# A cross-attention and FFN kernel: GpSimd no longer waits for the split probabilities before it subtracts the low parts of the next batch's norm

## What was changed

The wait for the fourth `lo_of_p` of the batch is taken out. GpSimd's order of work and its other waits stay: each `lo_of_xn` still waits for ScalarE's high part of its chunk.

```diff
--- before.py
+++ after.py
@@ -804,9 +804,6 @@
                     lo_of_sum(b - 1, S4, whole_S4, HI_S4)
                 if not first and not last:
                     q_dot_bk_of(b + 1, next_slot)
-
-
-                    pool.wait_ge(pT_lo_set, count(b, NT - 1))
                     for c in range(NT):
                         lo_of_xn(b + 1, c)
                 if last:
```

## The program it belongs to

```python
def _L0_xattn_ref(query, key, value, Wq, bq, Wk, bk, Wv, bv):
    q = jnp.einsum('bnd,ed->bne', query, Wq) + bq
    k = jnp.einsum('bnd,ed->bne', key, Wk) + bk
    v = jnp.einsum('bnd,ed->bne', value, Wv) + bv
    scores = jnp.einsum('bqd,bkd->bqk', q, k)
    attn = jax.nn.softmax(scores, axis=-1)
    return jnp.einsum('bqk,bkd->bqd', attn, v)

def _L0_ffn_ref(hidden_states, W, b, lora_down, lora_up, down_aux, up_aux):
    lilora_weight = up_aux @ (lora_up @ (lora_down @ down_aux))
    base = jnp.einsum('bsi,oi->bso', hidden_states, W) + b
    delta = jnp.einsum('bsi,oi->bso', hidden_states, lilora_weight)
    return base + delta

x = x + _L0_xattn_ref(_layernorm(x), ctx, ctx, Wq, bq, Wk, bk, Wv, bv)
x = x + _L0_ffn_ref(_layernorm(x), W, b, lora_down, lora_up, down_aux, up_aux)
```

## The kernel as it stood

| | |
|---|---|
| time, median of 3 runs | 1748.71 us (1748.69 to 1749.32) |
| the profiled execution | 1749.4 us, span 1747.5 us |
| busy: TensorE, VectorE, GpSimd, ScalarE | 1742.6, 1387.2, 1177.6, 797.8 us |
| granted TensorE clock | 1.00 of full speed |
| chain that ended last: share of TensorE | 96% |
| TensorE's waits, all of them | 1.1, 0.4, 0.3 and 0.2 us, once each |
| GpSimd's wait ahead of `lo_of_xn` (released by `lo_of_p`) | 157.0 us in 30 times |
| first output product of one batch: its chunks begin | 809.03, 809.73, 810.42, 811.10 us |

### One profiled run, no edit

One profiled execution on the slowest core, in us unless ns is written; L12 is line 12 of the kernel. 1 busy time (PEld: TensorE's weight loads), 2 busy tenths in 40 slices (PEclk: granted clock), 3 DMA queues, 4 the chain that ended last, 5 costly groups with the idle time before them and its releaser, 6 DMA issues.

```text
span 1747.5 us, 28952 instructions
## 1 busy us (share of the span) xinstructions
PE 1742.6 (100%) x8930; PEld 1494.2 (86%) x8930; DVE 1387.2 (79%) x2738; ACT 797.8 (46%) x1407; POOL 1177.6 (67%) x1205
## 2 busy tenths in 40 slices
PE   9999999999999999999999999999999999999999
PEld 7888888888888888888888888888888888888888
DVE  8887887787877778878788777888787887887855
ACT  5644544444444445444444444454444544444432
POOL 5966667667766677676667766776666667667754
PEclk9999999999999999999999999999999999999999
DMA  7355544555545555455544555554555545455532
GB/s 249 73 126 131 107 104 122 127 132 107 107 118 125 124 125 107 110 123 125 136 97 107 125 123 128 121 98 120 123 124 133 105 103 125 124 132 106 107 78 73
DMA packets 843490, 206.55 MB, mean 118 GB/s; under 512 B 790862, under 2 KB 791118, under 8 KB 843364
## 3 DMA queue, kind: packets, MB, share of 16 engines
q1 hardware_dynamic: 777604, 196.28, 47.6%
q10 hardware_dynamic: 65760, 8.66, 2.9%
HBM read 73.75 MB, written 33.55 MB: 61 GB/s over the span
## 4 chain that ended last, share of the span: by engine, by line
PE 96%; POOL 1%; DVE 1%; ACT 1%; DMA 1%; issue 0%; SPq 0%; POOLq 0%; DVEq 0%; ACTq 0%
PE bank_gv L1213 13%; PE bank_gv L1214 13%; PE bank_gv L1215 13%; PE bank_af L1213 7%; PE bank_af L1214 7%; PE bank_af L1215 7%; PE bank_s L1214 6%; PE bank_s L1213 6%; PE bank_s L1215 6%; PE bank_s L1233 6%; PE bank_s L1232 6%; PE bank_s L1230 6%; DMA rows_blocks<-in_wkT 1%; POOL rows_blocks L759 0%; POOL wf_lo L741 0%
## 5 line engine op out<-in xcount | busy, mean ns | idle before, releaser
L682 POOL TENSOR_TENSOR xnT_lo<-xnT_lo,xnT_hi 128x512 fp32r<-128x512 f32 x124 | 155.9, 1288 | 157.0 <-DVE gT_lo L829 157.0
L481 ACT ACTIVATE row<-x_sb,offset,rstd 128x512 f32<-128x512 f32 x128 | 104.2, 814 | 300.2 <-POOL offset L703 300.1
L882 DVE TENSOR_TENSOR x_sb<-bank_s,x_sb 128x512 f32<-128x512 f32 x217 | 147.0, 689 | 96.1 <-PE bank_s L1233 94.8
L1213 PE MATMUL bank_gv<-xnT_hi,m_hi 128*128 128x512 f32 x512 | 199.8, 390 | 0.3 <-POOL xnT_lo L682 0.3
L1213 PE MATMUL bank_gv<-wv_hi,ctx_hi 128*128 128x512 f32 x512 | 199.6, 390 | 0.2 <-POOL wv_lo L677 0.2
L1213 PE MATMUL bank_af<-v_hi,gT_hi 128*128 128x512 f32 x512 | 199.7, 390 | 0.0
L1214 PE MATMUL bank_af<-v_lo,gT_hi 128*128 128x512 f32 x512 | 199.6, 390 | 0.0
L1213 PE MATMUL bank_s<-ctx_hi,gT_hi 128*128 128x512 f32 x512 | 199.3, 389 | 0.0
L1214 PE MATMUL bank_gv<-xnT_lo,m_hi 128*128 128x512 f32 x512 | 199.2, 389 | 0.0
L1215 PE MATMUL bank_gv<-wv_hi,ctx_lo 128*128 128x512 f32 x512 | 199.2, 389 | 0.0
L1214 PE MATMUL bank_gv<-wv_lo,ctx_hi 128*128 128x512 f32 x512 | 199.2, 389 | 0.0
(11 more groups left out here) (177 smaller groups left out, 4691.3 us busy)
## 6 DMA issues: line engine op xcount, KB each, us to landing
x_sb<-in_x SPq DMA_DIRECT2D x128, 256.0 KB, 3.3
ctx_raw<-in_ctxT SPq DMA_DIRECT2D x32, 1024.0 KB, 5.6
out<-x_sb SPq DMA_DIRECT2D x127, 256.0 KB, 2.3
xnT_lo<-xn_blocks SPq DMA_DIRECT2D x496, 64.0 KB, 2.1
x1T_lo<-rows_blocks SPq DMA_DIRECT2D x496, 64.0 KB, 2.1
gT_lo<-rows_blocks SPq DMA_DIRECT2D x372, 64.0 KB, 2.1
gT_lo<-rows_blocks ACTq DMA_DIRECT2D x124, 64.0 KB, 2.2
x_sb<-in_wq SPq DMA_DIRECT2D x4, 256.0 KB, 4.8
```

The costliest lines, as they stand in the source:

```text
L481: act.activation(row[:, j % 2, :], x_sb[:, slot, j, :], ACT.Identity, bias=offset1[:, j:j + 1], scale=rstd1[:, j:j + 1]).then_inc(xn1_set, 1)
L682: pool.tensor_tensor(xnT_lo[:, c, :], full(xnT_lo[:, c, :]), full(xnT_hi[:, c, :]), ALU.subtract).then_inc(xnT_lo_set, 1)
L882: dve.tensor_tensor(y, halves(bank_), y, ALU.add).then_inc(f_taken, 1)
L1213: pe.matmul(bank_[:, :], l_hi, r_hi, start=(c == 0), stop=False)
```

## Timing with the edit

The edit cost 1.5% of the run time.

The changed kernel took 1774.79 us (median, 1774.52 to 1774.96) against 1748.86 us, four runs of each: a ratio of 1.0147 (95% interval 1.0135 to 1.0159), slower by 25.9 us. The profiled execution has a span of 1772.7 us against 1747.5 us, at the same granted clock of 1.0 of full speed.

The account below looks back on a forecast made before the run. TensorE was taken to bound the kernel, so ending GpSimd's wait gains nothing; turns between GpSimd's and VectorE's subtractions stall TensorE 0.93 us in each of thirty batches, 28 us. Forecast 1777 us, within 1748 to 1784.

Parts of the forecast that it names:

- No gain from ending GpSimd's wait: GpSimd's 5.24 us wait per batch costs nothing, as TensorE bounds the kernel with waits of 2.0 us in 1747.5.
- The two kinds of subtraction exclude each other by whole operations: GpSimd's 5.02 us of subtractions from 804.4 overlap VectorE's split-probability subtractions from 806.96; two-SBUF-operand operations exclude each other.
- They take turns, even when VectorE's are issued back to back: GpSimd's and VectorE's overlapping subtractions alternate, VectorE's first ending at 807.6, GpSimd's third at 808.85, VectorE's fourth at 811.9.
- VectorE kept its turn: Rival: VectorE's four back-to-back subtractions end by 810.8, ahead of 811.10; no stall, 1748.7 us; within 0.2% given 0.27.
- Which operation comes too late: In the output product, VectorE's third (811.3 against 810.42), or its second (810.65 against 809.73) if GpSimd goes first.
- main sum: One batch's turns with VectorE first after GpSimd's first two end at about 806.95; TensorE stalls 0.9 us at chunk three.
- The stall: TensorE's wait in the output product: 0.93 us in each of thirty batches, 28 us in all.

## Review

### Why the prediction held, and which term was off

The main cause of the 25.9 us: with the wait gone, GpSimd's four subtractions run beside VectorE's four subtractions of the split probabilities, and two of VectorE's in each batch are held until an operation of GpSimd is over. In the batch read here they take 1.75 and 1.78 us instead of 0.68 (1.66 to 1.75 and 1.78 over all 30); the second ends too late for the attention output's second chunk, and TensorE, which had no slack, loses 0.85 us in each of 30 batches. With the same overlap but VectorE's first operand in PSUM instead of SBUF, each of VectorE's four took 0.68 us and the time was 1749.4 us, that of the kernel before.

- **No gain from ending GpSimd's wait.** Right. The wait's 157 us left GpSimd's timeline, and its next wait, for the statistics, grew from 166.0 to 333.6 us. TensorE was the limit, and its waits summed to 2.0 us.
- **The two kinds of subtraction exclude each other by whole operations.** Right; it was read from one pair of another kind in the trace before, where VectorE took 1.80 us beside GpSimd. The Trainium skill names the pair in "SBUF — State Buffer", section "Who interferes with whom": a VectorE instruction with two SBUF inputs contends with a GpSimd instruction that reads SBUF. The trace agrees: 1.75 us with two SBUF operands beside GpSimd, 0.68 us with one in SBUF and one in PSUM.
- **They take turns, even when VectorE's are issued back to back.** Right, but the least founded step: the trace before had no such series, and the prediction said so. In the kernel after, the first two of VectorE's lose a turn each, with GpSimd's fourth let in between them. With GpSimd released after VectorE's first, it was the third and fourth (1.79 and 1.77 us) and the time was 1771.7 us. Had VectorE kept its turn, that kernel would have lost nothing; had both shared bandwidth, three would have been slow.
- **Which operation comes too late.** Half right. The prediction reckoned two orders, with TensorE held at the third chunk if VectorE has the first turn and at the second if GpSimd has it, both at 0.9 us, and took the first for its main sum. It was the second, in all 30 batches: in the one read here GpSimd's third subtraction began at 817.48 and VectorE's first at 817.57. The rows before pointed there. The sum's 806.95 for the end of GpSimd's first two starts them at 804.44, when ScalarE's fourth high part is ready. GpSimd's first subtraction needs only the first high part, so it can start when GpSimd is free, at 804.37, and its third at 804.37 + 2.51 = 806.88, ahead of VectorE's 806.96. That the time came out near all the same is luck in this step: both orders happened to give the same stall.
- **The stall.** The term was 0.93 us a batch, slightly above the 0.88 and 0.92 that its own times give; 0.85 was measured (a gap of 0.74 us and 0.11 until the matmuls are back in step), 0.86 by the times. Two errors partly cancel. VectorE's second was to end 1.62 us after the output product's start and ended 1.38 us after it (819.25 + 1.78 = 821.03 against 819.65), 0.24 earlier. Left out of the sum were the 0.06 us from there until TensorE starts and the 0.11 us until it is back in step. Hence 1777 us forecast and 1774.8 us measured.
- **A single lost turn is free.** With three of GpSimd's four subtractions ahead of VectorE and the fourth behind a wait, VectorE's first took 1.73 us and the kernel 1748.8 us; with GpSimd released after VectorE's second, the fourth took 1.79 us and the kernel 1749.2 us. The first low part is ready 1.4 us before its use, and the slack grows along the chunks, as VectorE makes one each 0.60 us and TensorE takes one each 0.69: 1.49 us at the second, 1.65 at the fourth (worked out from the profile before). One turn costs about 1.1 us and fits. Two cost 2.17 (1.07 + 1.10 in the kernel after), which is 0.68 too much at the second chunk; at the fourth it is about 0.5, which is why the kernel with GpSimd released after VectorE's first lost only 22.4 us.

### What to carry to other kernels

A wait that holds an engine off the critical path may be what keeps it out of the way of one whose results the bottleneck takes up: before it goes, list what would then overlap, and for each VectorE operation with two SBUF operands that would run beside GpSimd's subtractions count the wait for one operation of GpSimd (here about 1.1 us). Compare the sum with the slack to the first use, chunk by chunk, as the loss begins only where that is used up. If the overlap is wanted, release the engine part of the way through (after VectorE's second operation here, at no loss and no gain) or let one operand come from PSUM, where the value is there. Not tried: the program has TensorE wait ahead of each chunk, though only the chunk's third matmul, 0.46 us later, reads that low part.

### What the runs showed of the hardware

In these runs a series of operations issued back to back does not keep its turn on either side. Where VectorE's series was running first, GpSimd's first subtraction was held for 0.3 us (1.60 us instead of 1.30) and went in ahead of VectorE's next, which then took 1.79 us. The cost is lopsided, as GpSimd's operation is the longer one: a lost turn makes VectorE's 0.68 us into 1.66 to 1.79 us, and GpSimd's 1.30 into 1.60 to 1.76. All of it is recorded as busy time: VectorE's share rose from 79% to 82% with not one instruction more.
